# A fused GNN layer pair on one core: where the second layer's row norms stand, how its products are cut, and where the last stage takes its exponential

## What was changed

Three places change. In the merged loop the statistics, root, factors and scaling of `a2` move out of the end of body i (tile i-2) into body i+1, behind its filler's first hits (the same tile, then i-3), and the second half of the second product is cut into k pieces of 4, 2 and 2 where it had 3, 3 and 2. In the attention POOL's gathers start with 4 visits where they had 6, which leaves out the last 10 gathers; the lists are loaded as before. In the last stage ACT takes `relu(-high)` and then its exponential, where DVE took the minimum with zero and ACT the exponential, and ACT does that for batch i+1 ahead of the scaling of batch i.

```diff
@@ -868,7 +868,7 @@
                     pe.wait_ge(a1_out[1], min(t + 2, NODE_TILES) if isinstance(i, int) else t + 2)
                     if past(i, 2):
                         pe.wait_ge(a2_out[1], t)
-                    exact_product(ps_w[1], a1_terms, w2_terms, half(1), range(0, 3), KH)
+                    exact_product(ps_w[1], a1_terms, w2_terms, half(1), range(0, 4), KH)
                 if runs(i, 4):
                     t = i - 4
                     pe.wait_ge(x1_set, t + 1)
@@ -881,7 +881,7 @@
                 if follows(i):
                     pair(0)
                 if runs(i, 2):
-                    exact_product(ps_w[1], a1_terms, w2_terms, half(1), range(3, 6), KH)
+                    exact_product(ps_w[1], a1_terms, w2_terms, half(1), range(4, 6), KH)
                 if runs(i, 4):
                     t = i - 4
                     pe.wait_ge(x1_c, t + 1)
@@ -1011,6 +1011,9 @@
                     first_layer(i - 2, 1)
                 if follows(i):
                     relu(1)
+                if runs(i, 3):
+                    act.wait_ge(a2_var, i - 2)
+                    root(mv2).then_inc(a2_std, 1)
                 if runs(i, 4):
                     act.wait_ge(x1_var, i - 3)
                     root(mvx).then_inc(x1_std, 1)
@@ -1019,6 +1022,9 @@
                     root(mv1).then_inc(a1_std, 1)
                 if follows(i):
                     high(3, slot)
+                if runs(i, 3):
+                    act.wait_ge(a2_set, i - 2)
+                    normed(a2, mv2).then_inc(a2_n, 1)
                 if runs(i, 1):
                     act.wait_ge(a1_set, i)
                     normed(a1, mv1).then_inc(a1_n, 1)
@@ -1075,11 +1081,6 @@
                     t = i - 4
                     act.wait_ge(wh_set, t + 1)
                     act.dma_start(rows(e["table"], t), wh_row).then_inc(wh_stored, 16)
-                if runs(i, 2):
-                    act.wait_ge(a2_var, i - 1)
-                    root(mv2).then_inc(a2_std, 1)
-                    act.wait_ge(a2_set, i - 1)
-                    normed(a2, mv2).then_inc(a2_n, 1)
             pairs.begin(range(-1, 3))
             high(0, 0)
@@ -1226,6 +1227,8 @@
                 if follows(i):
                     hid_rest(1)
                     hit(1)
+                if runs(i, 3):
+                    spread(i - 3, a2, st2, mv2, a2_out, a2_var)
                 if runs(i, 4):
                     t = i - 4
                     chain.step(factors(t, mvx, y_std))
@@ -1235,6 +1238,8 @@
                     v.scalar_tensor_tensor(y, y, 0.0, xc, ALU.max, ALU.add).then_inc(xc_used, 1)
                     dve.wait_ge(xc_used, t + 1)
                     narrow(y, x1_var)
+                if runs(i, 3):
+                    factors(i - 3, mv2, a2_std).then_inc(a2_set, 1)
                 if runs(i, 0):
                     dve.wait_ge(h0_used, i + 1)
                     dve.wait_ge(e_mm, i + 1)
@@ -1278,9 +1283,6 @@
                 if follows(i):
                     hid_rest(2)
                     end_block()
-                if runs(i, 2):
-                    spread(i - 2, a2, st2, mv2, a2_out, a2_var)
-                    factors(i - 2, mv2, a2_std).then_inc(a2_set, 1)
             pairs.begin(range(-1, 3))
             low(0, 0)
@@ -1308,7 +1310,7 @@
     code_cols, ident, iota_row = e["dst_cols"], e["ident"], e["iota_row"]
     HG = HEADS * GROUP
     HALF = GROUP // 2 + 1
-    BY_ACT, FIRST = HEADS - 2, 3
+    BY_ACT, FIRST, AHEAD = HEADS - 2, 3, 4
     TOP, NODE = 3 * HEADS, 4 * HEADS
     TOP_WIDE, NODE_WIDE = 96, 256
     at = [e["SPARE"]]
@@ -1415,18 +1417,19 @@
                                          e["table"], bass.IndirectOffsetOnAxis(ap=idx[u][:, k:k + 1], axis=0)
                                          ).then_inc(whg_in[u], 16)
-            for p in range(RING):
+
+            for p in range(AHEAD):
                 gather(p)
             with nc.Fori(0, rounds.trips, engines=bass.OrderedEngineSet([pool.engine]), hint_back_edge=True):
                 rounds.begin()
                 for u in range(RING):
-                    gather(u + RING)
+                    gather(u + AHEAD)
                 rounds.end()
             for s in lists_in:
                 pool.wait_ge(s, pool.snap(rounds.trips * 32) + 32)
-            for s in whg_in:
-                pool.wait_ge(s, pool.snap(rounds.trips * (16 * GROUP)) + 16 * GROUP)
+            for u, s in enumerate(whg_in):
+                pool.wait_ge(s, pool.snap(rounds.trips * (16 * GROUP)) + (16 * GROUP if u < AHEAD else 0))
         @block.scalar
         def _(act):
@@ -1853,8 +1856,8 @@
         idle = take(arena, at, [1])
         x1_in = [sem("x1_in0"), sem("x1_in1")]
         stored = [sem("stored0"), sem("stored1")]
-        low_set, exp_set, var_set, res_set, normed, steps, pool_steps = [
-            sem(f"f_{n}") for n in "low exp var res normed steps pool_steps".split()]
+        low_set, relu_set, exp_set, var_set, res_set, normed, steps, pool_steps = [
+            sem(f"f_{n}") for n in "low relu exp var res normed steps pool_steps".split()]
         out, x1_dram = e["out"], e["x1_dram"]
         PAIRS = -(-BATCHES // 2)
         block = own.enter_context(nc.Block())
@@ -1915,15 +1918,23 @@
         @block.scalar
         def _(act):
+            def lowered(i):
+
+                act.wait_ge(low_set, i + 1)
+                nc.scalar.activation(low, high, ACT.Relu, scale=-1.0).then_inc(relu_set, 1)
+                act.wait_ge(relu_set, i + 1)
+                nc.scalar.activation(low, low, ACT.Exp, scale=-1.0).then_inc(exp_set, 1)
+
             def body(i, q, j):
-                act.wait_ge(low_set, i + 1)
-                nc.scalar.activation(low, low, ACT.Exp).then_inc(exp_set, 1)
+                if not isinstance(i, int) or i + 1 < BATCHES:
+                    lowered(i + 1)
                 act.wait_ge(res_set, i + 1)
                 for n in range(BATCH):
...
                 ins.then_inc(normed, 1)
+            lowered(0)
             halves(act, body)
         @block.vector
@@ -1935,11 +1946,12 @@
                 chain.step(v.tensor_scalar(den, s[:, :, C:GROW].rearrange("p h c -> p (h c)"), DEN_EPS, None,
                                            ALU.add))
                 chain.step(v.reciprocal(den, den))
-                chain.step(v.tensor_tensor(high.rearrange("p (h c) -> p h c", c=C), s[:, :, 0:C],
-                                           den.rearrange("p (h c) -> p h c", c=1).to_broadcast(
-                                               [P, BATCH * HEADS, C]), ALU.mult))
-
-                v.tensor_scalar(low, high, 0.0, None, ALU.min).then_inc(low_set, 1)
+                if not isinstance(i, int) or i > 0:
+                    dve.wait_ge(exp_set, i)
+                v.tensor_tensor(high.rearrange("p (h c) -> p h c", c=C), s[:, :, 0:C],
+                                den.rearrange("p (h c) -> p h c", c=1).to_broadcast([P, BATCH * HEADS, C]),
+                                ALU.mult).then_inc(low_set, 1)
+                dve.wait_ge(low_set, i + 1)
                 dve.wait_ge(x1_in[q], (j + 1) * 16)
                 if not isinstance(i, int) or i >= 2:
                     dve.wait_ge(stored[q], j * 16)
```

## The program it belongs to

```python
e = relu(ea @ ee_w1 + ee_b1) @ ee_w2 + ee_b2
h = (1 + eps) * x + segment_sum(x[src] + e, dst)
h = relu(ln(h @ w1 + b1) * g1 + be1)          # 256 -> 1024
h = relu(ln(h @ w2 + b2) * g2 + be2)          # 1024 -> 1024
x1 = layernorm(x + relu(ln(x + h @ w3 + b3)))
alpha = segment_softmax(leaky_relu(e_src + e_dst), dst)
agg = segment_sum(alpha * (x1 @ W.T)[src], dst)
out = layernorm(x1 + elu(agg))
```

## Baseline

| what | value |
|---|---|
| median of 3 runs | 3614.05 us (3613.07 to 3618.82) |
| profiled execution: time, span | 3621.26 us, 3618.9 us |
| busy: PE, DVE, ACT, POOL | 2809.4, 2476.4, 1878.5, 1980.3 us |
| PE busy in 1000 to 1300 us, 1300 to 1600 us | 278.93 and 280.34 of 300 us, granted clock 1.00 |
| PE busy in 2400 to 2700 us (attention) | 207.10 of 300 us, granted clock 0.99 |
| gathers of the attention (L1414 POOL) | 960, mean 1025 ns, 984.2 us busy |
| last stage | from about 3512 us to the end of the span |

### Its profile

The page is one execution under the profiler, slowest core; times in us unless marked ns, Lnnn a source line. Parts: engine busy times, 40 slices in busy tenths (PEclk is TensorE's granted clock), DMA queues, the critical chain, the costliest instruction groups (busy, mean ns, idle before and its releaser), DMA issues. The chain is left out here.

```text
span 3618.9 us, 81624 instructions
## 1 busy us (share of the span) xinstructions
PE 2809.4 (78%) x16239; PEld 2348.1 (65%) x16240; DVE 2476.4 (68%) x7565; ACT 1878.5 (52%) x5859; POOL 1980.3 (55%) x1965
## 2 busy tenths in 40 slices
PE   0577889999999999999999983766677777787850
PEld 0466777777777877878787772655555565566640
DVE  7466666666666666666666654777777777777766
ACT  2233444555555555555555542666666666666643
POOL 3677655444443433333333324777777777777752
PEclk9999999999999999999999995999999999989885
DMA  8999977766666655555555552333333333343433
GB/s 281 249 259 245 220 190 185 178 165 160 159 154 152 154 137 141 132 136 130 131 138 130 132 102 73 101 100 99 99 101 103 101 103 102 102 105 103 106 97 122
DMA packets 392307, 513.29 MB, mean 142 GB/s; under 512 B 141126, under 2 KB 207436, under 8 KB 392268
## 3 DMA queue, kind: packets, MB, share of 16 engines
q0 software_dynamic: 183168, 377.48, 41.6%
q1 hardware_dynamic: 177996, 106.55, 11.8%
q10 hardware_dynamic: 31104, 28.83, 2.6%
HBM read 478.59 MB, written 34.05 MB: 142 GB/s over the span
## 5 line engine op out<-in xcount | busy, mean ns | idle before, releaser
L706 POOL DMA_INDIRECT xg<-x_parts,idx x952 | 931.0, 978 | 1130.8 <-DMA idx<-in_srcT 885.7
L1414 POOL DMA_INDIRECT sums<-wh_table,gidx x960 | 984.2, 1025 | 306.2 <-issue 285.5
L1562 PE MATMUL ps_att<-sums,hits_r 128*128 128x260 f32 x1870 | 511.8, 407 | 0.0
L1456 ACT ACTIVATE sums<-sums 128x64 f32<-128x64 f32 x1880 | 487.9, 337 | 6.1
L1127 DVE SCALAR_TENSOR_TENSOR hid_low<-ps_hid,hid_high 128x512 fp32r<-128x512 f32 x461 | 316.3, 686 | 194.8 <-ACT hid_high L934 193.2
L934 ACT ACTIVATE hid_high<-ps_hid 128x512 fp32r<-128x512 f32 x461 | 273.0, 592 | 281.5 <-PE ps_hid L740 279.5
L738 PE MATMUL ps_hid<-ee_whl,ea_high 128*128 128x256 f32 x922 | 269.0, 313 | 145.1 <-DVE ea_low L1120 103.6
L1562 PEld LDWEIGHTS ps_att<-sums,hits_r 128*128 128x128 f32 x1870 | 353.1, 205 | 41.3
L754 PE MATMUL ps_sum<-xg,edge_hits 128*128 x920 | 285.8, 311 | 110.1 <-DVE edge_hits L1135 101.4
L800 PE MATMUL ps_w<-w_high,a_high 128*128 128x512 f32 x784 | 332.4, 424 | 1.3 <-DVE a_low L1175 0.8
L802 PE MATMUL ps_w<-w_high,a_low 128*128 128x512 f32 x784 | 310.1, 396 | 0.0
(11 more groups left out here) (222 smaller groups left out, 6671.8 us busy)
## 6 DMA issues: line engine op xcount, KB each, us to landing
ea<-in_eaT SPq DMA_DIRECT2D x476, 128.0 KB
sums<-wh_table,gidx POOLq DMA_INDIRECT x960
xg<-x_parts,idx POOLq DMA_INDIRECT x952, 3.5
arena<-in_x ACTq DMA_DIRECT2D x98, 128.0 KB, 2.1
wh_table<-arena ACTq DMA_DIRECT2D x49, 130.0 KB, 2.2
staged<-in_x SPq DMA_DIRECT2D x7, 896.0 KB, 11.2
x_parts<-x_high SPq DMA_DIRECT2D x7, 896.0 KB, 9.0
x_rows<-arena ACTq DMA_DIRECT2D x49, 128.0 KB, 3.4
```

Of the source, the lines that this page charges most:

```text
L706: g.indirect_dma_start(xg[:, BLOCK * u + k, :], None, e["x_parts"].bitcast(F32R), bass.IndirectOffsetOnAxis(ap=idx[u][:, k:k + 1], axis=0) ...
L1414: g.indirect_dma_start(rows_by_slot[:, GROUP * u + k, :], None, e["table"], bass.IndirectOffsetOnAxis(ap=idx[u][:, k:k + 1], axis=0)).then ...
L1456: ins = a.activation(row[:, 0:C], row[:, 0:C], ACT.Copy, scale=row[:, C:GROW])
L1562: mm = t.matmul(ps_sum[p % 2][:, :, :], hits[:, at, :], whg[:, at, :, :], start=(k == 0), stop=(k == GROUP - 1))
```

## Expected

TensorE was taken as the merged loop's limit, about 280 of 300 us busy at a clock of 1.00. Terms: 3614 + 40 (loop) - 14 (last stage) - 5 (gathers) = 3635 us; predicted 3634, range 3588 to 3662.

## Timing with the edit

Run time went up by 0.8%.

The kernel after takes 3640.24 us (median of 5 runs, 3634.61 to 3644.45) against 3613.07 us (median of 5, 3601.44 to 3618.82): ratio 1.008, 95% interval 1.0058 to 1.0101. It is slower, by some 27 us.

What follows compares the result with a forecast made beforehand.

Steps and rivals of the forecast that it cites:

- The row norm in the middle of the body stalls TensorE: Merged loop: ACT scales `a2` only behind the first layer's root and a copy, so TensorE stalls 3 us a body.
- the 1.9 us that DVE got ahead of the first layer's statistics: Merged loop: the norm's statistics, aggregate and factors delay ACT's root of the first layer from 1536.41 to about 1538.3.
- The net of 0.9 us a body: Merged loop: 1.8 us lost less 0.9 saved in each body, over some 44 bodies +40 us.
- the stretch with the first hits: Merged loop: the wait for first hits goes once DVE's second-layer norm is gone there, 0.9 us saved a body.
- One more k piece in front covers a wait: Merged loop, second product: the larger piece covers most of the wait for the half-scaled `a2`, 0.5 us.
- The last stage, 14 us: Last stage: no DVE minimum and a shorter wait save 1.8 us in five batches, some 5 in the second.
- Ten gathers fewer, 5 us: Behind the attention: ten gathers at 1,025 ns go, half of them behind the other engines' end, 5 us saved.
- The opposite way that was named: Merged loop: DVE and ACT arrive sooner, a body gains 0.6 us, 26 us in all, 3569 us; chance of faster 0.22.

## Review

### Why the prediction came out as it did, and where its steps missed

Slower was forecast, 3634 us (its terms add up to 3635), and 3640 us was measured (ratio 1.008). The main cause is that the row norm of `a2` moved to the middle of the body in the merged loop, which ends 47 us later (2249.3 against 2202.0 us); the two other places give 22 to 23 us back. With the whole loop put back to that of before and the rest kept, the kernel took 3588 us against 3608, ratio 0.995. With only the pieces of the product put back, so that the norm's move stood alone in the loop, it took 3671 us against 3614, ratio 1.017. The norm's move is the whole difference between these two, some 77 us; the pieces give some 31 of them back.

**The row norm in the middle of the body stalls TensorE: right, as a mechanism.** The forecast said that ACT, which works in order, would scale `a2` only behind the root of the first layer and a copy, and TensorE would wait 3 us for it. It waits 2.4 us in each body (100.7 us over 42 waits); by starts, the turn of `a2` begins 2.81 us behind the turn ahead of it where it was 0.22 us, 2.6 us more. That ACT works in order is also what the Trainium skill has in "PSUM — Partial Sum Buffer", section "Engine vs sequencer instructions" ("ScalarE/VectorE/GpSimdE queues are strict FIFO"); in the trace the scaling that TensorE needs starts at 1524.24, behind the root at 1523.67 and the copy at 1523.92.

**But the stall is not by itself what the loop lost.** With ACT's scaling of `a2` moved ahead of that root the stall vanished, yet a body fell only from 34.15 to 33.83 us: the wait went over to `h_low` (1.14 us) and to the half-scaled `a2` (0.43 us). (ACT copies the turned input of the first layer into `h_high` and DVE then takes the rest into `h_low`; the half-scaled `a2` is its first turned half, which ACT scales and puts through the relu.) What holds the body is a chain on ACT: root of `a1`, copy, scaling of `a1` (1.24 us and 0.86 us of waiting for DVE's factors), relu, `h_high`, half-scaled `a2`. The result of the scaling of `a1` is wanted only in the next body. With it moved behind the half-scaled `a2` as well, a body took 31.87 us and the kernel 3517 us, ratio 0.976. DVE had exactly the same work in the same order in that run, so the 1.9 us that DVE got ahead of the first layer's statistics, of which the forecast made much, did not make the kernel slower by itself. They count through ACT's order: in the traces the root of `a1` began 0.7 us ahead of TensorE's turn of `h0` in the kernel before (1536.41 and 1537.10) and 1.0 us behind it in the kernel after (1523.67 and 1522.71). The forecast followed the chain as far as its sum needed and did not ask which link in it could wait.

**The net of 0.9 us a body: too large, and made up for by terms that were missing.** An undisturbed body grew by 0.55 us (33.60 to 34.15). Read from starts, the stall costs 2.6 us where the forecast had 3.0, the larger piece and the waits that vanish behind it give 1.3 back where it had 1.2 (4.06 us from the turn of `a2` to that of its second half became 3.50, and the next piece is 0.7 us shorter), and the stretch with the first hits is 0.77 us shorter where it had 0.9. So the mis-sized term is the stall, by 0.4 us. Over the 43 full bodies of the loop that makes 22 of the 40 us that they took longer. The other 18 are the clock (twelve falls at 1.5 us), for which the forecast had no term: the granted clock fell to its lower level in 13 of 33 slices of 50 us, behind stalls of 2.4 us, against one before, and a body with a fall is 1.5 us longer. With the stall taken away no slice fell and the full bodies took 33 us less, of which the shorter body (0.3 us, 43 times) explains 14. A second missing term stands where the tiles run out: the last five bodies took 116.1 us against 104.5. It belongs to the norm's move, since these bodies took 112.0 to 116.2 us in every run that kept it, with the stall or without, and 100.8 to 104.5 in those that did not. The start of the loop was 3.9 us shorter, nearly as much as two runs of the same loop differ (508.5 and 505.3 us to the same point). That 40 us were forecast for the loop, and 40 measured in its full bodies and 47 in all, is luck: one term was too large and two were missing.

**One more k piece in front covers a wait: right, but another wait than said, and more.** The forecast gave it the 0.5 us of the wait for the half-scaled `a2`. Alone on the kernel before, the cut into 4, 2 and 2 made it 0.9914 of before (3579 us), and a body 0.69 us shorter, three products of 0.23 us: the wait for `h_low`, which the forecast did not list, is gone, and that for the half-scaled `a2` stayed (20.2 us against 20.8). With the pieces put back to 3, 3 and 2 in the kernel after, it took 3671 us, ratio 1.017. There the turn of the second half of `a2` starts 0.69 us behind the one before it where it was 0.22: the larger piece covers that wait behind the stall too.

**The last stage, 14 us: 10.7 us.** The wait for the exponential shrank as forecast in the second batch (5.33 to 1.50 us) and went wholly in the others; over the stage it had been 19.5 us. The second batch gave 4.8 us for the 5 forecast; the five behind it gave 5.9 together for 9. The step that failed is the sum over these: it left out that the store and the next load of `x1` hang behind the scaling, which the change moved back. DVE then waits up to 3.50 us for that load, 16.0 us in six batches where it was 1.5.

**Ten gathers fewer, 5 us: 12 us.** The gap between the last ACT instruction of the attention and the last stage fell from 14.1 to 2.15 us. The estimate priced the issue of the gathers only, not that POOL also waits, before the next stage, for the last of them to land: 9.8 us lay between the start of the last gather and the next stage.

The opposite way that was named, a stall 1.5 us shorter and 3569 us, did not come; the stall was 0.4 to 0.6 us shorter.

### What to carry to other kernels

When a step moves into a busy stretch, list for each engine there the instructions whose results are wanted soon and those that can wait for the next body, and put the second kind last: here one scaling of 1.24 us in the wrong place of ACT's order was worth 88 us. That is the worth of the order and not of the norm's move: in the kernel before ACT also scales `a1` ahead of `h_high`, TensorE waits there for `h_low` and the half-scaled `a2` (21.8 and 20.8 us in 1500 us), and no run moved that scaling alone. What the norm's move is worth in a good order is therefore open. A stall that vanishes when its releaser is moved may only have gone to the next wait; compare the length of the body, and starts with starts, not the list of waits. And count a repeated stall of TensorE of some 2.4 us with what the granted clock does behind it.

### What the runs showed of the hardware that was not expected

The granted clock fell although TensorE was busy for about 87 to 93% of each slice: 13 of 33 slices of 50 us with a stall of 2.4 us in each body, none of 33 with waits of 1.14 and 0.43 us instead, and 24 of 33 with the stall of 2.4 us and a shorter piece of products behind it. In the first of these kernels a fall made a body 1.5 us longer, in the last 0.8 to 1.0 us. A fall came behind some stalls and not behind others of the same length (one at 1126.84 us had it, one at 1525.52 us had not); what decides between them no run here shows.

An indirect gather that nobody reads costs more than its issue: the start of the next stage followed the start of the last one by 9.8 us.
